# Layer 1 attention: two 64-row score tiles side by side, and the row maxima half a group earlier

**Profile.** How to read it: one execution, slowest core, us unless ns; L and a number is a source line. 1 busy time by engine, 2 the same in 40 slices (tenths; PEclk the granted TensorE clock), 3 DMA queues, 4 the chain that set the end, 5 groups by cost and what they waited for, 6 DMA issues and landing times.

```text
span 627.5 us, 8463 instructions; the slowest of 8 cores (622.3 to 627.5 us)
## 1 busy us (share of the span) xinstructions
PE 566.7 (90%) x2924; PEld 352.4 (56%) x2924; DVE 403.1 (64%) x736; ACT 367.1 (58%) x551; POOL 264.6 (42%) x217
## 2 busy tenths in 40 slices
PE   6698999989998899998889888888999997989996
PEld 6443455444544345544455444445766776878885
DVE  4657867787676857658675665966563356655554
ACT  5457875776575556474544565475556645555553
POOL 2144644555455533275320212222433444556664
PEclk7889999999997999699997899999999998999999
DMA  4324833233210111100000000000000000000000
GB/s 122 78 60 112 251 101 95 62 85 99 64 32 2 35 38 35 33 1 0 1 2 1 1 1 1 1 2 1 1 1 1 0 2 2 1 17 1 2 1 17
DMA packets 16147, 21.35 MB, mean 34 GB/s; under 512 B 2369, under 2 KB 9826, under 8 KB 16098
## 3 DMA queue, kind: packets, MB, share of 16 engines
q1 hardware_dynamic: 16098, 20.74, 12.4%
HBM read 11.79 MB, written 0.55 MB: 20 GB/s over the span
## 4 chain that ended last, share of the span: by engine, by line
PE 57%; DVE 21%; ACT 12%; issue 7%; POOL 1%; DMA 1%; SPq 0%; POOLq 0%; ACTq 0%; DVEq 0%
PE ring L1344 34%; PE O L1344 11%; PE Y L1344 9%; DVE nm L1089 3%; DVE nm L1216 3%; DVE qk L1078 2%; ACT qk L855 2%; ACT qk L860 2%; DVE qk L1083 2%; PE Y L1440 1%; DVE st L1042 1%; ACT Pt L871 1%; ACT nrm L840 1%; DVE oT L1109 1%; ACT th L965 1%
## 5 line engine op out<-in xcount | busy, mean ns | idle before, releaser
L1344 PE MATMUL ring<-qk 128*128 128x512 f32 (+2 forms) x640 | 183.8, 438 | 24.0 <-ACT qk L924 8.3
L1344 PEld LDWEIGHTS ring<-qk 128*128 128x128 f32 (+2 forms) x640 | 99.7, 194 | 110.4 <-issue 69.3
L794 POOL TENSOR_TENSOR hs<-hs,th 128x512 f32<-128x512 f32 x64 | 92.5, 1446 | 106.9 <-DVE th L1292 106.8
L1344 PE MATMUL O<-Pt,V 128*64 128x512 f32 (+1 forms) x512 | 107.6, 632 | 4.8 <-ACT hs L881 2.7
L1216 DVE TENSOR_REDUCE nm<-ring 128x2 f32<-128x1024 f32 x64 | 76.9, 1221 | 37.7 <-PE ring L1344 37.3
L871 ACT ACTIVATE Pt<-ring 128x1024 f32<-128x1024 f32 x64 | 65.4, 1023 | 52.0 <-PE ring L1344 51.6
L1292 DVE SCALAR_TENSOR_TENSOR th<-th,ring 128x512 f32<-128x512 f32 x64 | 44.0, 687 | 80.7 <-ACT th L965 80.7
L1089 DVE TENSOR_REDUCE nm<-ring 128x2 f32<-128x1024 f32 x64 | 75.0, 1217 | 31.9 <-PE ring L1344 31.8
L934 ACT ACTIVATE Pt<-ring 128x1024 f32<-128x1024 f32 x64 | 65.1, 1023 | 39.5 <-PE ring L1344 39.5
L753 POOL TENSOR_TENSOR PS<-PS,Pt 128x1024 f32<-128x1024 f32 x32 | 76.3, 2385 | 22.1 <-ACT Pt L871 21.1
L962 ACT ACTIVATE hs<-ring 128x512 f32<-128x512 f32 x64 | 38.2, 597 | 72.0 <-PE ring L1344 72.0
(11 more groups left out here) (188 smaller groups left out, 711.3 us busy)
## 6 DMA issues: line engine op xcount, KB each, us to landing
qk<-qk SPq DMA_DIRECT2D x64, 128.0 KB, 2.3
wgu<-wgu SPq DMA_DIRECT2D x8, 512.0 KB, 3.8
wd<-wd SPq DMA_DIRECT2D x8, 256.0 KB, 3.9
biasd<-tabx SPq DMA_DIRECT2D x1, 2048.0 KB, 10.0
xin<-x SPq DMA_DIRECT2D x4, 256.0 KB, 4.0
Pt<-wqkv SPq DMA_DIRECT2D x1, 768.0 KB, 7.2
Pt<-wmod SPq DMA_DIRECT2D x2, 256.0 KB, 5.0
out<-acc SPq DMA_DIRECT2D x4, 128.0 KB, 1.8
```

What stands on the lines that cost most here:

```text
L794: pool.tensor_tensor(hs[:, turn(ph, n), :], hs[:, turn(ph, n), :], th[:, n % 2, :], ALU.mult).then_inc(hs_up.sem, 1)
L1344: return pe.matmul(o, lhsT, rhs, start=start, stop=stop, **k)
```

**Timings so far.**

| what | value |
| --- | --- |
| time, median of three runs | 630.3 us |
| profiled execution: its own time, and its span | 629.36 us, 627.5 us |
| TensorE busy | 566.7 us (90%) |
| VectorE busy | 403.1 us (64%) |
| ScalarE busy | 367.1 us (58%) |
| GpSimd busy | 264.6 us (42%) |
| chain that ended last: TensorE, VectorE, ScalarE, issue | 57%, 21%, 12%, 7% |
| first and last score exponential of layer 1 start at | 295.3 us, 499.6 us |

**Reference program.**

```python
scale = E ** (-0.5)                                   # E = 128, H = 16 heads, d = 8
q = (x @ Wq.T).reshape(B, S, H, d).transpose(0, 2, 1, 3)
k = (x @ Wk.T).reshape(B, S, H, d).transpose(0, 2, 1, 3)
v = (x @ Wv.T).reshape(B, S, H, d).transpose(0, 2, 1, 3)
attn = softmax(einsum('bhsd,bhtd->bhst', q, k) * scale, axis=-1)
attn = attn + rel_bias[None]
out = einsum('bhst,bhtd->bhsd', attn, v)              # then layernorm, gate, residual
g = einsum('bsh,ehf->ebsf', x, w_gate)                # mixture: all 8 experts
u = einsum('bsh,ehf->ebsf', x, w_up)
h = silu(g) * u
expert_out = einsum('ebsf,efh->ebsh', h, w_down)
```

**Patch.** The projection of a group now writes 128 rows: each head has four slots of eight rows (three with its weights, the fourth zero), so two heads fill rows 0 to 63 and two fill rows 64 to 127. Query and key are split into high and low parts by per-row scales over all 128 rows. The keys are kept in two masked copies instead of four, each with one head alive in either half. A maxima or score step issues two 64-row matmuls, one for each half, into the two banks of its unit. The maxima land in the fourth slots: the transposed maxima are added to the query operand by VectorE over 128 rows, where ScalarE copied four rows. Three operand buffers replace two. The step list moves: the first half of a group's maxima runs in the second half of the group two before it, the second half in the first half of the group before it (two groups, `late`, have all eight in the first half of the group before); `proj1` and `mt1` leave the group's end for places inside it.

```diff
+    late = (1, G)
+    def maxima1(n, s):
+        if s >= 4:
+            return [(n + 2, s - 4)] if n + 2 < len(groups) and n + 2 not in late else []
+        if n + 1 == len(groups):
+            return []
+        return [(n + 1, 2 * s), (n + 1, 2 * s + 1)] if n + 1 in late else [(n + 1, s + 4)]
...
-                if nxt:
-                    add(nxt[0], "max1", nxt[1], 2 * jc + hp)
                 if jc and not hp:
                     add(k, "pv1", g, jc - 1)
+                if nxt and (jc, hp) == (2, 0):
+                    add(nxt[0], "mt1", nxt[1])
+                for m, i in maxima1(n, 2 * jc + hp):
+                    add(groups[m][0], "max1", groups[m][1], i)
+                if n + 2 < len(groups) and (jc, hp) == ((3, 1) if n + 2 == G else (0, 1)):
+                    add(groups[n + 2][0], "proj1", groups[n + 2][1])
...
-        if n + 2 < len(groups):
-            add(groups[n + 2][0], "proj1", groups[n + 2][1])
-        if nxt:
-            add(nxt[0], "mt1", nxt[1])
...
# GpSimd
-                for h in range(HG):
-                    pool.tensor_scalar(K1[g % 2][0:96, h, :], as32(ks[:, :]), mask[:, h:h + 1], 1.0,
+                for e in range(2):
+                    pool.tensor_scalar(K1[trio(ph, g)][:, e, :], as32(ks[:, :]), parity[:, e:e + 1], 1.0,
...
# ScalarE
-                act.activation(X1[g % 2][0:96, :], u[0:96, 0, :], COPY).then_inc(hi1_up.sem, 1)
+                act.activation(X1[trio(ph, g)], u[:, 0, :], ID, scale=signq[:, 0:1]).then_inc(hi1_up.sem, 1)
-            def mt1(ph, g):
-                act.activation(X1[g % 2][96:100, :], unit(ph, "mt1", g)[0:4, 0, :], COPY).then_inc(m1_up.sem, 1)
...
# VectorE
-                dve.tensor_tensor(X1[g % 2][32:64, :], u[32:64, 0, :], as32(X1[g % 2][32:64, :]), ALU.subtract
+                dve.scalar_tensor_tensor(X1[trio(ph, g)], u[:, 0, :], slot[:, 1:2], as32(X1[trio(ph, g)]), ALU.mult, ALU.add
+            def mt1(ph, g):
+                dve.tensor_tensor(X1[trio(ph, g)], unit(ph, "mt1", g)[:, 0, :], as32(X1[trio(ph, g)]), ALU.add
...
# TensorE
+            def half_rows(i):
+                return slice(2 * QR * i, 2 * QR * i + 2 * QR)
             def max1(ph, g, k):
-                for j in range(2):
-                    c = 2 * half + j
-                    i = mm(u[:, j, :], X1[b][0:96, c * P:(c + 1) * P], K1[b][0:96, h, :])
+                for i2 in range(2):
+                    r = half_rows(i2)
+                    i = mm(u[:, i2, :], X1[b][r, c * P:(c + 1) * P], K1[b][r, e, :])
...
             def sc1(ph, g, jc, hp):
                 for i2 in range(2):
-                    i = mm(u[:, i2, :], K1[b][:, 2 * hp + i2, jc * P:(jc + 1) * P], X1[b][:, :])
+                    r = half_rows(i2)
+                    i = mm(u[:, i2, :], K1[b][r, hp, jc * P:(jc + 1) * P], X1[b][r, :])
```

More of the change, by code:

```diff
@@ L11 @@
 X = mybir.AxisListType.X
+XY = mybir.AxisListType.XY
 CORES = 8
@@ L305, in build_program @@
         be = sb("be", [1, D])
-        w1 = sb("w1", [P, 2, 2, G, 3, QR], F32R)
+        w1 = sb("w1", [P, 2, 2, H1, 4, DH1], F32R)
         wv = sb("wv", [P, D])
@@ L317, in build_program @@
         rev = sb("rev", [P, E0])
-        mask = sb("mask", [96, HG])
+        slot = sb("slot", [P, 4])
+        onerow = sb("onerow", [P, 1])
+        signq = sb("signq", [P, 1])
+        signk = sb("signk", [P, 1])
+        parity = sb("parity", [P, 2])
         neghalf = sb("neghalf", [P, NC])
@@ L347, in build_program @@
         nm0 = sb("nm0", [P, 2, NC, 2])
-        nm1 = sb("nm1", [P, 2, NC, HG])
+        nm1 = sb("nm1", [P, NC, P])
         sm = sb("sm", [P, NC, 2, E1])
@@ L354, in build_program @@
         oh = sb("oh", [P, NC, E0])
-        ks = sb("ks", [96, S], F32R)
+        ks = sb("ks", [P, S], F32R)
         rz1 = sb("rz1", [P, NC, HG])
@@ L362, in build_program @@
         acc = sb("acc", [P, NC, D])
-        ws = sb("ws", [P, 2, 2, 2, FF // 2], F32R)
         V1 = V[:, :, :].rearrange("p c (h m) -> p c h m", h=H1)
-        X1 = [qk[:, i, 0, 0, :] for i in range(2)]
-        K1 = [qk[:, i, 2:4, :, :].rearrange("p a b n -> p (a b) n") for i in range(2)]
+        X1 = [qk[:, 0, 0, 0, :], qk[:, 1, 0, 0, :], qk[:, 0, 1, 0, :]]
+        K1 = [qk[:, 0, 2, :, :], qk[:, 1, 2, :, :], qk[:, 0, 3, :, :]]
         OT = [oT[:, 0:2, :].rearrange("p a n -> p (a n)")[:, 0:S + 2 * P],
@@ L385, in build_program @@
         fTs = [fT, hT]
+        ws = (w0[:, :, :].rearrange("p a n -> p (a n)")[:, 0:4 * FF]
+              .rearrange("p (q a k n) -> p q a k n", q=2, a=2, k=2))
         stage = Pt[:, :, :, :].rearrange("p a b n -> p (a b n)")
@@ L425, in build_program @@
         s_init = sem("vector_init")
+        s_slots = sem("slot_columns")
         gates_ps = signal("gates_ps", 1, 1)
@@ L465, in build_program @@
         hi1_up = signal("hi1_up", 2 * G, 0)
-        m1_up = signal("m1_up", G, 0)
         p1_up = signal("p1_up", 2 * NC * G, 0)
@@ L489, in build_program @@
         max1_up = signal("max1_up", 8 * G, 0)
+        m1_up = signal("m1_up", G, 0)
         att_up = signal("att_up", G, 0)
@@ L511, in build_program @@
         vt_up = signal("vt_up", 1, 0)
-        km_up = signal("km_up", HG * G, 0)
+        km_up = signal("km_up", 2 * G, 0)
         g1_up = signal("g1_up", 1, 0)
@@ L600, in turn, with trio @@
             return (n if ph.first else NF + n) % NH
+        def trio(ph, g):
+            return (g if ph.first else G + g) % 3
         def pieces(ph, n):
@@ L692, in _ @@
             pool.memset(upper[:, :], 1.0).then_inc(s_gconst, 1)
-            pool.memset(mask[:, :], 1.0).then_inc(s_gconst, 1)
-            pool.wait_ge(s_gconst, 3)
+            pool.wait_ge(s_gconst, 2)
             pool.affine_select(out=ident[:, :], in_=ident[:, :], compare_op=ALU.not_equal, fill=1.0,
@@ L699, in _ @@
                                base=0, pattern=[[1, P]], channel_multiplier=-1).then_inc(s_gconst, 1)
[L701 to L707, removed]
             pool.memset(neghalf[:, :], -0.5).then_inc(s_gconst, 1)
@@ L711, in _ @@
             pool.memset(cs[:, 0, :], 0.0).then_inc(s_gconst, 1)
+            pool.memset(nm1[:, :, :], 0.0).then_inc(s_gconst, 1)
             pool.memset(rawt, 0.0).then_inc(s_tab, 1)
@@ L784, in proj1 @@
                 pool.wait_ge(lo1_up.sem, lo1_up.at(ph.path, t, 2 * g + 1))
-                for h in range(HG):
-                    pool.tensor_scalar(K1[g % 2][0:96, h, :], as32(ks[:, :]), mask[:, h:h + 1], 1.0,
+                if ph.first and g == 0:
+                    pool.wait_ge(s_slots, 5)
+                for e in range(2):
+                    pool.tensor_scalar(K1[trio(ph, g)][:, e, :], as32(ks[:, :]), parity[:, e:e + 1], 1.0,
                                        ALU.mult, ALU.mult).then_inc(km_up.sem, 1)
@@ L795, in gu @@
                                    ).then_inc(hs_up.sem, 1)
-            pool.wait_ge(s_gconst, 21)
+            pool.wait_ge(s_gconst, 15)
             run(pool, {"scb": scb_step, "xp": xp, "ln": ln,
@@ L810, in init @@
                 if n == 0:
-                    act.wait_ge(s_gconst, 4)
+                    act.wait_ge(s_gconst, 3)
                     for i in range(2):
@@ L818, in init @@
                         act.activation(w0[:, 0, q], raw0[:, q], COPY).then_inc(s_whi, 1)
[L819 to L822, removed]
             def ht(ph, l):
@@ L917, in proj1 @@
                 u = unit(ph, "proj1", g)
-                act.activation(X1[g % 2][0:96, :], u[0:96, 0, :], COPY).then_inc(hi1_up.sem, 1)
-                act.wait_ge(km_up.sem, km_up.at(ph.path, t, HG * g - 1))
-                act.activation(ks[:, :], u[0:96, 1, :], COPY).then_inc(hi1_up.sem, 1)
-            def mt1(ph, g):
-                act.wait_ge(mt1_ps.sem, mt1_ps.at(ph.path, ph.k, g))
-                act.activation(X1[g % 2][96:100, :], unit(ph, "mt1", g)[0:4, 0, :], COPY).then_inc(m1_up.sem, 1)
+                if ph.first and g == 0:
+                    act.wait_ge(s_slots, 5)
+                act.activation(X1[trio(ph, g)], u[:, 0, :], ID, scale=signq[:, 0:1]).then_inc(hi1_up.sem, 1)
+                act.wait_ge(km_up.sem, km_up.at(ph.path, t, 2 * g - 1))
+                act.activation(ks[:, :], u[:, 1, :], ID, bias=onerow[:, 0:1], scale=signk[:, 0:1]
+                               ).then_inc(hi1_up.sem, 1)
             def sc1(ph, g, jc, hp):
@@ L979, in _ @@
                     "pv0": pv0, "z0": z0, "zt": zt_step, "gate0": gate0, "v1": v1,
-                      "tv": tv_step, "proj1": proj1, "mt1": mt1, "sc1": sc1, "d1": d1, "route": route, "gu": gu})
+                      "tv": tv_step, "proj1": proj1, "sc1": sc1, "d1": d1, "route": route, "gu": gu})
         @block.vector
@@ L1005, in init @@
                 if n == 3:
+                    dve.memset(as32(w1[:, :, :, :, 3, :].rearrange("p a k h m -> p (a k h) m")), 0.0
+                               ).then_inc(s_wsp, 1)
                     dve.wait_ge(s_w1, 16)
                     for k in range(2):
[L1009 to L1013, removed]
```

(67 more changed lines are left out.)

**Forecast.** TensorE was taken to bound layer 1. From 630.3 us, 34 us came off (25 issue time, 9 waits) and 11 us were given back for VectorE's limit, the mid-group projection and activation-chain waits: 607 us, range 598 to 619.

**After the run.** Change in run time: +1.3%.

The changed kernel takes 639.63 us (median of six runs, 636.14 to 640.92) against 631.25 us for the kernel before in the same comparison: the ratio is 1.0131, 95% interval 1.0106 to 1.0156: slower, by less than 2% but clear of the noise. The profiled execution took 640.92 us; its span is 639.2 us.

What follows compares the result with a forecast made beforehand.

Steps and rivals of the forecast that it cites:

- The tiles overlap: Layer 1's 128 score and 128 maxima matmuls, as 64-row pairs, overlap like layer 0's: 49 us less TensorE busy time.
- the 25 us: Layer 1: about half of the 49 us of TensorE busy time taken off, counted as issue time saved.
- The wait at the group's end goes away: Layer 1 group ends: moving the maxima removes 8.3 us of waits and part of 4.7 us for reductions, say 9 us.
- VectorE becomes the next limit, group 3 can't fall below 14 or 15 us: Layer 1: VectorE, 12.15 us in group 3, gains eight additions of about 0.7 us; part of the 11 us given back.
- The way to the slower side: Layer 1: ring stalls on mid-group projection and late key masks, 5 us in each of eight groups, 636 us; slower 0.06.

**Why the prediction was wrong.**

Forecast were 607 us and a gain of 23 us, all of it in layer 1; measured is a loss of 8.4 us, 639.6 against 631.25 us, a ratio of 1.013. Layer 1 goes through eight groups of four heads, numbered from 0; its stage, from the first to the last score exponential, got only 1.3 us shorter in the mean of the cores (204.0 to 202.7 us).

The main cause: the TensorE time that the 64-row tiles save ran into VectorE's row maxima, which the new list of steps bunches. With whole maxima the new list costs the kernel with tiles 10.3 us (629.3 us with the list of before, 639.6 us with the new one); with maxima over half of the keys, 31.6 us less VectorE work (408.8 to 377.2 us), it costs nothing, and both take 615.7 us. So this edit takes 23.9 us off the changed kernel, and only 7.2 us off the kernel before. Two things add to it: TensorE spent twice as long at half its clock in the stage, and the stretch ahead of the stage grew by 5.6 us in the mean.

- **The tiles overlap: right, but the 25 us did not come.** The forecast priced a 64-row matmul at 0.20 us against 0.41 and 0.37. It is 0.21 us, and with the tiles alone, under the old list of steps, group 3 went from 18.7 to 15.8 us. But of the 25 us that the forecast took as issue time saved, the tiles under the old list gave 2.0 us in the kernel and 6.0 us in the stage; where both kernels take maxima over half of the keys, the tiles give 7.6 us (623.3 to 615.7 us).
- **The wait at the group's end goes away: right, but it was no gain.** The forecast took 8.3 us off for the row of maxima and part of 4.7 us for reductions. The 8.3 us went; the wait for reductions rose from 5.1 us in the whole stage to 14.6 us.
- **"VectorE becomes the next limit, group 3 can't fall below 14 or 15 us": the step that failed.** The forecast read VectorE's 12.15 us from the group of before and took for granted that each group keeps its eight maxima. By the step list in the diff, groups 0 and 3 get twelve, since the next group's projection comes too late for an early start while the group after it does start early. VectorE then has 16.9 us in group 3, which took 20.4 us at the full clock instead of 18.7. With 128-row matmuls in this list the group took 21.5 us, so the list does this without the tiles too. No run moved the projection alone, which the list also puts into the group.
- **The clock was not priced.** Time at 1.2 GHz in the stage rose from 12.8 to 25.6 us in the mean of the cores and from 13.7 to 41.0 us on the slowest of the profiled execution. Between two cores with the same work, 27.3 us more at the half clock went with a stage 11.0 us longer. Since the metric is the slowest core, and the spread of the cores grew from 5.2 to 15.4 us, this weighs fully: the mean core lost 4.6 us, the slowest 11.7. Neither part alone does it: tiles with the old list take 629.3 us, the new list with 128-row matmuls 632.5, both 639.6. Matmuls of zeros put into the waits lowered the half-clock time to 16.6 us but ended at 641.3 us, so the clock is at most a part of the cause. What in TensorE's activity made the clock fall was not isolated.
- **The stretch ahead of layer 1 was not priced.** VectorE builds the new constants in the second head pair of layer 0; that pair went from 14.4 us to between 17.4 and 18.9 us on seven cores and 16.0 us on one. The passage from layer 0's last exponential to layer 1's first took 1.9 us more. On the slowest core of the profiled execution 6.6 of the 11.7 us lost lie ahead of the stage. The last pair of layer 0, in which layer 1's first eight maxima run, took 19.2 us up to layer 1's first exponential instead of 17.7, and 15.7 with maxima over half of the keys, so that part goes with the maxima; no run took the setup away.
- **The way to the slower side named the wrong wait.** It was given as the mid-group projection and late key masks. Waits for key masks are 2.6 us in the stage; the maxima's are 14.6 us.

The Trainium skill, "TensorEngine Tiling (Array Packing)", section PSUM Bottleneck, says that tiling speeds up TensorE but not the emptying of PSUM. The runs agree: the reduction takes 1.22 us before and after, and shortening it was worth three times as much in the changed kernel (23.9 against 7.2 us). "TensorE: Matmul & The Clock Gate", in its section on PSUM-queue depth-cycling, tells of small TensorE pauses between groups of matmuls that make the clock swing between its two levels. The clock records here hold only those two levels, and the half-clock time doubled; that short pauses did it is not shown.

**What to carry to other kernels.**

Before a step list is changed, count what each engine gets in every group and not in the mean: here twelve reductions where eight had been made a group longer, 20.4 us for 18.7, although its matmuls had become shorter. When the busiest engine is made faster, look at its granted clock too, core by core: here 27 us more at 1.2 GHz went with 11 us more of length, some 0.4 us for each, and the slowest core is the time. If another engine empties every result, try first what shorter work there is worth: here halving the reductions (which leaves out half of the keys, so it is a measurement and no remedy) took off 7 us without the tiles and 14 to 24 us with them.

**What the runs showed of the hardware.**

A VectorE operation of 16x255 elements in the setup took 0.34 us on all eight cores before and 1.97 us on all eight after. Its place in time, first before and then after with the GpSimd operation beside it:

```profile
48.23 0.34 DVE L1018 TENSOR_SCALAR att<-att,xres 16x255 f32<-16x255 f32 x1
```

```profile
50.82 2.38 POOL L764 TENSOR_TENSOR PS<-Pt 128x1024 f32<-128x1024 f32 x1 [5.91 <-PE Y L1375]
...
51.38 1.97 DVE L1043 TENSOR_SCALAR att<-att,xres 16x255 f32<-16x255 f32 x1
```

After, it starts while GpSimd's 2.38 us operation runs (to 53.20 us) and ends 0.15 us behind it; before, on this core, no GpSimd operation ran at that time. The Trainium skill, "SBUF — State Buffer", section Who interferes with whom, says that some VectorE operations, this kind among them, can contend with GpSimd, and that the two then take a shared pair of ports in turn, each for a whole instruction. The trace agrees for this operation; two of the same kind with 128x1 elements, which started under the same GpSimd operation at 50.85 and 51.03 us, took 0.26 us each, so not every one of the kind is held. No run moved the operation away from the other one.

Adding work made the kernel faster: 128-row matmuls one after the other in place of the overlapping 64-row ones took the changed kernel from 639.6 to 632.5 us, and its layer 1 stage from 25.6 to 9.4 us at the half clock (mean of the cores). Each score was then the sum of two heads' scores.
